# Moving the expert-output stores to another queue and the next layer's early work to later tiles

### Which function is being tuned?

```python
x = x + _L0_xattn_ref(ctx_1024, ctx_1024, _layernorm(x, axis=-1), mask, W_fc, b_fc)
x = x + _L0_ffn_ref(_layernorm(x, axis=-1), w_router, W1, b1, W2, b2, Ws1, bs1, Ws2, bs2)
#   per token: sum over its top 2 experts e of gate_e * (gelu(x @ W1[e].T + b1[e]) @ W2[e].T + b2[e]),
#   and the shared expert
x = x + _L1_attn_ref(_layernorm(x, axis=-1), W_qkv, b_qkv, W_out, b_out, w_sur, b_sur, threshold)
...
```

### What does the change do?

`EARLY_AT` is replaced by one number: step q of `l1_early` comes after tile q + 6 of group 1 (steps 0 to 8), the rest behind the last tile. The store of each evacuated block is taken from ScalarE's queue and put into SyncE's, at fixed places among the fetches.

```diff
--- before.py
+++ after.py
@@ -219,8 +219,7 @@
 TILES_IN = len(TILES_AT)
 RANK0 = 71
 RANK1 = 5
-EARLY_AT = {3: [0], 4: [1], 5: [2], 6: [3], 8: [6], 12: [13], 13: [14]}
-EARLY_IN = max(q for qs in EARLY_AT.values() for q in qs) + 1
+EARLY_A1 = 6
 SENT1 = 10
 
 CTX_AT = {-1: [("keys", 0), ("keys", 1)], 0: [], 1: [("keys", 2), ("keys", 3)], 2: [("values", 0), ("values", 1)], 7: []}
@@ -1133,8 +1132,8 @@
                     tile_down(g, i)
                     if g == 0 and i == RANK1:
                         rank(1)
-                    for q in EARLY_AT.get(i, []) if g == 1 else []:
-                        l1_early(q, window_tile)
+                    if g == 1 and i >= EARLY_A1:
+                        l1_early(i - EARLY_A1, window_tile)
                 if g == 0:
                     for j in range(FJ):
                         shared_up(1, j)
@@ -1146,7 +1145,7 @@
                         turn_sent(1, q)
             del free["h0"], free["h1"]
             free["s0"] = (hidden, L0F_USES)
-            for q in range(EARLY_IN, 36):
+            for q in range(TILES - EARLY_A1, 36):
                 l1_early(q, ring)
 
         def l3_route(g):
@@ -1771,9 +1770,6 @@
                 act.wait_ge(*after(y_stored, 16 * BLOCKS0))
             act.wait_ge(*after(tile_ps, g * TILES + last))
             act.activation(y_tile[:, k, 0:n], bank[f"e{k % 2}"][:, 0:n], ACT.Copy).then_inc(evacuated[0], 1)
-            act.wait_ge(*after(evacuated, BLOCKS0 * g + k + 1))
-            act.dma_start(y_sent[g][4 * k * P:last * P, :].rearrange("(i p) f -> p i f", p=P),
-                          y_tile[:, k, 0:n].rearrange("p (i f) -> p i f", f=E)).then_inc(y_stored[0], 16)
 
         def l0_mixture():
             done = 0
@@ -1797,12 +1793,12 @@
                         tile_gelu(g, i + 2)
                     if i % 4 == 3 or i == TILES - 1:
                         evacuate(g, i // 4)
-                    for q in EARLY_AT.get(i, []) if g == 1 else []:
-                        l1_early(q)
+                    if g == 1 and i >= EARLY_A1:
+                        l1_early(i - EARLY_A1)
                 if g == 0:
                     for j in range(FJ):
                         shared_gelu(1, j)
-            for q in range(EARLY_IN, 36):
+            for q in range(TILES - EARLY_A1, 36):
                 l1_early(q)
 
         def l3_route(g):
@@ -2474,7 +2470,7 @@
                 statistics(A1, b)
                 normalised(A1, b)
             for q in range(36):
-                l1_early(q, window_tile if q < EARLY_IN else ring)
+                l1_early(q, window_tile if q < TILES - EARLY_A1 else ring)
                 if q == 31:
                     combine(2)
                     statistics(A1, 2)
@@ -3350,6 +3346,12 @@
                 sp.wait_ge(*after(turned_x_ps, BLOCKS0))
             sp.dma_start(xg, x_sent[g].rearrange("(i p) f -> p i f", p=P)).then_inc(x_there[0], 16)
 
+        def store_block(g, k):
+            n = min(4 * k + 4, TILES) - 4 * k
+            sp.wait_ge(*after(evacuated, BLOCKS0 * g + k + 1))
+            sp.dma_start(y_sent[g][4 * k * P:(4 * k + n) * P, :].rearrange("(i p) f -> p i f", p=P),
+                         y_tile[:, k, 0:n * P].rearrange("p (i f) -> p i f", i=n)).then_inc(y_stored[0], 16)
+
         zero_row, one_row = d["rows01"][0:1, :], d["rows01"][1:2, :]
         mask_keys_row = m_scr.rearrange("t p -> (t p)").unsqueeze(0)
         sp.dma_start(x[:], d["x"].rearrange("b (j p) f -> p (b j) f", p=P)).then_inc(d_x, 16)
@@ -3413,6 +3415,8 @@
             g, i = divmod(n, TILES)
             if n + RING < 2 * TILES:
                 fetch_down(n + RING)
+            if n == TILES - 1:
+                store_block(0, BLOCKS0 - 1)
             if n + RING + 2 < 2 * TILES:
                 fetch_up(n + RING + 2)
             if n == 6:
@@ -3420,6 +3424,8 @@
                 sp.dma_start(m_scr[:, :], maskrow[:]).then_inc(d_mrow, 16)
             if n == SENT1:
                 fetch_sent(1)
+            if i % 4 == 3 or n == 2 * TILES - 1:
+                store_block(g, i // 4)
         for b in (0, 1):
             self_attention_inputs(A1, b)
         sp.wait_ge(*after(tile_ps, 2 * TILES))
```

### What does the profiler show before the change?

One profiled execution on the slowest core, in us unless ns is written; L12 is line 12 of the kernel. 1 busy time (PEld: TensorE's weight loads), 2 busy tenths in 40 slices (PEclk: granted clock), 3 DMA queues, 4 the chain that ended last, 5 costly groups with the idle time before them and its releaser, 6 DMA issues.

```text
span 1168.4 us, 21148 instructions
## 1 busy us (share of the span) xinstructions
PE 934.0 (80%) x8055; PEld 535.6 (46%) x8055; DVE 784.0 (67%) x1986; ACT 583.9 (50%) x1083; POOL 277.3 (24%) x353
## 2 busy tenths in 40 slices
PE   5777769998996365777679999997578788689999
PEld 4233324444986243555423335665123233446667
DVE  6886788952235788777679935776978786764412
ACT  2455636673746085877537783231056455234332
POOL 2843320002230647965410000002220001100000
PEclk9788979999999576788769999999578898789999
DMA  8324230012775401670134018001004000100000
GB/s 311 104 69 108 54 125 2 3 46 84 246 218 172 136 1 55 184 144 2 48 105 153 2 20 133 1 1 55 1 27 137 2 2 1 36 1 1 10 1 10
DMA packets 53609, 82.12 MB, mean 70 GB/s; under 512 B 7044, under 2 KB 35157, under 8 KB 52005
## 3 DMA queue, kind: packets, MB, share of 16 engines
q1 hardware_dynamic: 46548, 74.19, 22.6%
q10 hardware_dynamic: 5936, 4.48, 1.4%
q0 software_dynamic: 1024, 2.10, 0.6%
HBM read 59.65 MB, written 21.63 MB: 70 GB/s over the span
## 4 chain that ended last, share of the span: by engine, by line
PE 53%; DVE 29%; ACT 6%; issue 4%; POOL 4%; DMA 3%; SPq 1%; ACTq 0%; DVEq 0%; POOLq 0%
PE ps_v L812 7%; DVE mx L2181 6%; PE ps_s L1023 5%; PE ps_e L1013 5%; PE ps_e L702 4%; PE ps_e L1210 2%; DVE mx L2173 2%; PE ps_s L1197 2%; PE ps_s L1080 2%; DVE ps_s L2155 2%; ACT work L1642 2%; PE ps_e L717 2%; PE ps_s L732 2%; PE ps_e L1093 2%; DVE xn L2125 2%
## 5 line engine op out<-in xcount | busy, mean ns | idle before, releaser
L1642 ACT ACTIVATE work<-ps_e 128x512 f32<-128x512 f32 x406 | 223.1, 597 | 111.0 <-PE ps_e L702 106.6
L3029 POOL TENSOR_TENSOR rstd<-rstd,halves 128x2 f32<-128x2 f32 x52 | 36.7, 705 | 592.3 <-DVE rstd L2112 591.9
L2181 DVE TENSOR_REDUCE mx<-ps_s 128x2 f32<-128x1024 f32 x128 | 153.5, 1221 | 23.6 <-PE ps_s L732 21.4
L812 PE MATMUL ps_v<-work,vaug 128*32 128x256 f32 x1536 | 129.8, 413 | 5.2 <-ACT work L1630 5.2
L702 PE MATMUL ps_e<-q_stack,ctx_stack 52*128 52x256 bf16 (+1 forms) x684 | 121.9, 292 | 9.7 <-ACT work L1642 3.6
L732 PE MATMUL ps_s<-ctx_stack,q_stack 49*128 49x512 bf16 (+1 forms) x296 | 92.3, 456 | 40.5 <-DVE mx L2181 30.7
L2155 DVE CUSTOM_DVE_ANT_0 ps_s<-ps_s,work 128x512 f32<-128x512 f32 x128 | 85.5, 713 | 10.6 <-PE ps_s L732 4.7
L702 PEld LDWEIGHTS ps_e<-q_stack,ctx_stack 52*128 52x128 bf16 (+1 forms) x684 | 43.4, 98 | 80.0 <-ACT work L1642 47.8
L1745 ACT ACTIVATE work<-ps_s,keep 128x512 f32<-128x512 f32 x64 | 43.8, 687 | 67.9 <-PE ps_s L1023 66.6
L2386 DVE SCALAR_TENSOR_TENSOR x<-ps_e,gates,x 128x128 f32<-128x128 f32 x64 | 19.4, 346 | 60.9 <-PE ps_e L1013 58.0
L812 PEld LDWEIGHTS ps_v<-work,vaug 128*32 128x32 f32 x1536 | 31.3, 111 | 49.3 <-issue 35.6
(11 more groups left out here) (478 smaller groups left out, 2250.3 us busy)
## 6 DMA issues: line engine op xcount, KB each, us to landing
ffn_w<-in_L0f_up SPq DMA_DIRECT2D x30, 258.0 KB, 3.7
ffn_w<-in_L0f_down SPq DMA_DIRECT2D x30, 256.0 KB, 3.9
q_stack<-q_scr SPq DMA_DIRECT2D x32, 192.0 KB
ffn_w<-in_L1f_w SPq DMA_DIRECT2D x1, 3456.0 KB, 12.7
q_scr<-parts SPq DMA_DIRECT2D x16, 192.0 KB, 2.1
c_scr<-ffn_w SPq DMA_DIRECT2D x12, 256.0 KB, 7.2
kx_scr<-ffn_w SPq DMA_DIRECT2D x12, 256.0 KB, 3.9
ctx_stack<-kx_scr SPq DMA_DIRECT2D x2, 1536.0 KB
```

The lines of the kernel that those rows point to most:

```text
L812: m = pe.matmul(ps_v[j * COLS:(j + 1) * COLS, 0:S], values(b * nkt + k, g % 4 * GROUP + j), pt[:, j % 2, k % 2, :], start=(k == 0), stop=( ...
L1642: act.activation(pt[:, parity, :, :].rearrange("p k q -> p (k q)"), bank[exp_bank(use, h, parity)], ACT.Exp).then_inc(exped, 1)
L2181: m = dve.tensor_reduce(mx[:, b, :, pair, part], ps_s[i][:], AX, ALU.max, negate=True)
```

### What were the times without the change?

| what | value |
|---|---|
| time, median of 3 runs | 1169.75 us (1164.63 to 1170.12) |
| profiled execution | 1169.75 us, span 1168.4 us |
| busy over the span | PE 934.0 us, DVE 784.0 us, ACT 583.9 us, POOL 277.3 us |
| tiles of group 0, then of group 1 | PE busy 23.14 of 24.00 us from 300 to 324; 13.00 of 13.00 us from 347 to 360 |
| last store of group 0 (192 KB) | issued on ScalarE's queue at 323.61 us; such stores land in 2.5 us |
| square root of the layer 1 map on ScalarE | starts at 360.77 us |
| TensorE from 375 to 386 us | busy 0.30 of 11.00 us |

### What was predicted before the run?

TensorE bounds the tiles; behind them a chain through layer 1's query split sets the end. Delays of 4 to 4.5 us, less 0.5 us returned, gave about 1173.5 us, range 1167 to 1179.

### Faster or slower?

New time over old: 1.0056, so slower.

| | before | changed |
|---|---|---|
| median | 1166.93 us (20 runs) | 1174.38 us (20 runs) |
| ratio to before | | 1.0056, 95% interval 1.0034 to 1.0079 |
| profiled execution's own time, span | 1169.75 us, 1168.4 us | 1177.24 us, 1175.9 us |

The change makes the kernel slower by 0.56%, some 6.5 us. The three runs of before that the forecast started from had a median 2.8 us above that of the 20.

The account below looks back on a forecast made before the run.

Parts of the forecast that it names:

- both mechanisms of the delay: On the way to layer 1's query split: group 0's last store held behind tile 19's fetch; norm and projections three tiles later.
- the class held likeliest: Whole kernel's time: a change within half a per cent, given chance 0.58, against faster 0.12 and slower 0.30.
- The half microsecond that was to come back: ScalarE's queue, last DMA issue of group 0: it stands before work TensorE waits for, so moving it returns 0.5 us.
- The late store, and where it would leave: SyncE's queue, group 0's last store: leaves near 339.8 instead of 323.6, lands near 342.5; gathers end near 352.
- TensorE's wait for the norm, 2.5 us: Moved norm step in group 1: TensorE arrives at 351.4 and waits 2.5 us for batch 0's norm, ready near 354.
- the second projection: TensorE in group 1, behind the norm step: taken near 362.5 instead of 355.24.
- The slack of 4.5 us between rows ready and rows turned: Before the query split: rows were ready some 4.5 us before TensorE turned them; the later square root uses that up.
- The sum, 4 us at the split: Layer 1's query split: square root near 369.3 instead of 360.8, 8.5 us minus 4.5 of slack, leaves 4 us.
- The strongest way to faster: Combine of batch 2, 5.96 us, no longer beside GpSimd's long products: gives back 4.7 us, 1166 us with smaller delay.

### Why was the prediction right, and which of its terms were mis-sized?

The forecast was 1173.5 us, 3.75 us above the 1169.75 us it started from, and the measured change is 0.56% slower, some 6.5 us. The direction and both mechanisms of the delay were right; the size was short by 2.8 us, and the class held likeliest, within half a per cent, was missed by a little (the interval is 0.34 to 0.79%). The half microsecond that was to come back did not come where it was forecast. That 1174.38 us lies so near the forecast is in part luck: over 20 runs the kernel before took 1166.93 us.

The main cause has two parts of about equal weight, measured in one traced execution of each kernel, in the stretch from the first GELU of group 1 to the split of layer 1's queries, which grew from 34.49 to 43.59 us, by 9.1 us.

- **A store held in an in-order queue: 4.5 us, 2.86 of them a later norm step and 1.64 TensorE's half clock behind the wait.** The last expert-output store of group 0 stood in SyncE's queue behind the fetch for tile 19, which waits for the first GELU of group 1. It left at 338.62 instead of 323.61 us, the gathers began at 342.96 instead of 326.04 us, and TensorE waited 2.43 us for the norm. With that one store issued a tile earlier and all else as changed, the stretch was 39.09 us and the time 0.21% above before instead of 0.56%. Those two times have overlapping intervals; with the early steps left where they were, the held store alone made the kernel 1.00% slower (0.62 to 1.38%), and the same kernel with that store a tile earlier was at 0.9996 of before (0.9968 to 1.0023).
- **Early steps later, norm and projections by three tiles and the square root by four: 3.85 us.** With them moved and the stores left on ScalarE's queue the time was 0.26% up (interval 0.05 to 0.47%) and the stretch 38.34 us. The remaining 0.75 us: in the kernel with that one store a tile earlier TensorE came to the norm step 1.09 us later than with the early steps moved alone (15.55 against 14.46 us behind the first GELU) and waited 0.86 us for one tile's weights on the way, and 0.33 us came back on ScalarE. Whether the stores made the weights late is not shown.

In the time less shows: 6.5 us, with an interval of 4.0 to 9.2 us that holds 9.1 only at its edge. In the traces group 1 began 1.6 us sooner in the changed kernel, so that the split came 7.5 us later by the clock of the trace (379.99 against 372.47). Whether it begins sooner on average is not shown.

Point by point:

1. *The late store, and where it would leave.* Right: 338.6 us against a forecast of 339.8, gathers from 343.0 against 342.5, norm of batch 0 done at 354.7 against 354. Within it the landing was sized too low: from the store's issue to the first gather 4.34 us (338.62 to 342.96) passed, not 2.7; group 1 happened to begin 1.1 us sooner than forecast, which hid this. The 2.4 us of the kernel before was the short case: in the five other kernels it was 4.2 to 6.0 us, the longest with the store on ScalarE's queue, so the queue is not what makes it long.
2. *TensorE's wait for the norm, 2.5 us.* Right in size, 2.43 us, and in part by luck: counted from the first GELU of group 1, the norm was ready 1.8 us later than forecast (18.3 against 16.5 us) and TensorE came to it 2.1 us later (16.0 against 13.9), held up for the most part by waits for weights. What was left out is what the wait does to the clock. The granted clock was 1.00 (2.4 GHz) ahead of it and 0.55 from 354.8 to 358.6 us, nearly all at 1.2 GHz, so the next tile's two products took 1.92 and 1.54 us instead of 1.06 each. Norm step and tile, from 354.81 to the projection's start at 358.57, took 3.76 us, where they took 2.12 before. By the Trainium skill, page "TensorE: Matmul & The Clock Gate", Part 1, the halved clock is the default and activity releases it. The trace agrees: the clock was 1.00 again from 358.6 us. Both together, a norm step 0.9 us later than forecast and 1.6 us of slow clock, are most of why the second projection was taken at 365.26 us and not at 362.5.
3. *The slack of 4.5 us between rows ready and rows turned, which would be used up.* Right in size: before, the rows were ready at 366.84 and turned at 371.42 us, 4.58 us later. After, they were ready at 378.31 and turned at 378.45, so 4.44 us of it were used. But TensorE had then idled 6.08 us and turned them at a granted clock of 0.50: 1.09 us instead of 0.60. That 0.49 us was not in the sum.
4. *The sum, 4 us at the split.* From the first GELU of group 1: second projection taken 11.60 us later (28.86 against 17.26), square root another 1.45 later (behind the last GELU and a table load, as forecast), less 4.44 of slack, plus 0.49 for the slow turn: 9.1 us. Counted the same way the forecast had 9.0 us for the projection and the square root, 7.8 of it the projection, less 4.5, so the mis-sized term is the second projection, 3.8 us short: 1.6 us are the half clock behind the wait and 1.6 us the store's slower landing; the last 0.6 us is in smaller steps.
5. *0.5 us back from ScalarE's queue, at the last store of group 0.* Wrong. The idle time between the last evacuation of group 0 and the next GELU was 0.50 us before and 0.43 us after. It was a wait for TensorE's product, and the DMA issue of 0.37 us lay inside it, in the first of these rows of the kernel before; the third is of the changed kernel:

```profile
323.61 0.37 ACTq L1775 DMA_DIRECT2D y_sent<-work  x1
324.07 1.42 ACT L1753 ACTIVATE work<-ps_s,keep 128x512 f32<-128x512 f32 x2 [0.50 <-PE ps_s L1056]
324.13 1.49 ACT L1752 ACTIVATE work<-ps_s,keep 128x512 f32<-128x512 f32 x2 [0.43 <-PE ps_s L1055]
```

   Taking an instruction out of an engine that waits for another gains only what exceeds that wait. Some did come back at another store, the third of group 1, which stood right ahead of the last GELU before the square root: with the early steps moved and the stores left on ScalarE that GELU started 1.49 us behind TensorE's product for it, in the changed kernel 1.16 us, and the square root 0.33 us sooner with it. The Trainium skill, "DMA: Bandwidth & Descriptors", section "Issuing engines are not separate DMA queues", says that a second issuing engine saves only the sequencer's time to issue. The trace agrees: 0.07 us came back at one store and 0.33 us at the other, for issues of 0.37 us each, and with eight stores on SyncE's queue and none held the ratio was 0.9996. Besides, the forecast took its half microsecond off twice. Tiles 1.79 us apart, as in the kernel before, bring TensorE to the moved norm step at 351.8 us without it and at 351.3 with it; the forecast's 351.4 held most of it already.
6. *The strongest way to faster*, a combine of batch 2 that no longer falls beside GpSimd's long products, did not come about: it took 5.97 us again, 7.56 us later. GpSimd's products hang on the same chain and moved with it, from 395.26 to 402.82 us.

From the first evacuation of group 0 to the first GELU of group 1 the changed kernel was 1.05 us quicker (32.49 against 33.54 us). That is not the change: the shared expert's product of 32 matmuls took 3.78 us at a granted clock of 1.00 against 5.41 at 0.68, and the quick form also came with the early steps moved alone, the slow one also with the change's last store of group 0 moved ahead of the fetch.

### What carries over to other kernels?

Before moving a DMA to a queue that also holds waiting fetches, list what each neighbour in that queue waits for: a store is as late as the latest wait ahead of it, here 15 us, and one place earlier in the loop it cost nothing that the time shows. Then follow what the store feeds (here a gather, a norm and a step of TensorE in program order) and find the slack at each join. When work is moved later to avoid a wait, price it by the join it feeds: early steps three tiles later used up the slack of 4.4 us there and cost 3.85 us beyond it. And two halves of a change don't add: stores alone cost 11.8 us in the stretch, steps alone 3.85, both together 9.1, since the later steps hid part of the wait that the store caused.

### What did the runs show of the hardware that was not expected?

A wait of TensorE costs more than its length. In the changed kernel, 2.43 us of waiting took the granted clock from 1.00 to 0.55 over the next 3.8 us. The view of windows of the changed kernel, columns stretch, length, busy time (and instructions) of PE, PEld, DVE, ACT and POOL, granted clock, DMA share, GB/s:

```profile
346.00:352.00 6.00, 5.22 (x47) 5.25 (x48) 0.98 (x4) 3.47 (x13) 4.48 (x6) 1.00 1.05 357
352.00:354.80 2.80, 0.38 (x4) 0.20 (x3) 1.76 (x8) 0.72 (x3) 1.54 (x3) 1.00 1.04 349
354.80:358.60 3.80, 3.79 (x20) 3.80 (x21) 2.13 (x9) 1.49 (x5) 0.86 (x3) 0.55 0.55 190
358.60:362.00 3.40, 3.40 (x26) 2.87 (x25) 2.48 (x5) 1.62 (x6) 1.39 (x3) 1.00 0.51 100
```

The clock fell when work had begun again, and came back at 358.6 us. With the stores moved alone the wait of 8.92 us cost two products of 1.91 us each instead of 1.06 and part of a third on top; there the clock was at 0.50 from 351 to 354 us already, with TensorE idle. In the kernel before, a wait of 3.78 us was followed by 0.68 over the next 5.3 us, while the wait of 0.86 us for weights in the changed kernel left the clock at 1.00. And the same stretch of the same code, the shared expert's 32 matmuls, took 3.8 or 5.4 us from one kernel's execution to another's, which makes differences of under 2 us between single traces uncertain where the clock is not looked at.
